# Key tiles alternated between the two row halves of the array, biases loaded by one transfer, the second branch's stacks issued later

## What was changed

1. Tile k of the keys goes to row half k % 2 in the scores, and the value columns follow it. The maxima take the other half than the scores of their step, so the two maxima of one pair lie in different row halves; each pair then covers one 512-key chunk of each half.
2. The biases of q and k come by one transfer instead of eight.
3. The matmuls that sum the recurrence's states are interleaved with the first branch's value projection.
4. For the second branch, ScalarE writes the projection once (float32), and GpSimd makes the high part from it, which ScalarE made before; GpSimd also takes over the wait for the first stacks.
5. The second branch's keys are stacked two units later, behind the row transfers of that unit; its queries are stacked one head at a time between the pieces of the feed-forward weights.

```diff
+def tile_of(k):
+    return k % HALVES, k // HALVES
+
+def half_of(m):
+    return (m + LEAD + 1) % HALVES
...
-                h = n - OCH * H + H - 2
+                h = n - OCH * H + BATCH
                 if 0 <= h < H:
                     sp.wait_ge(parts_ready, 2 * QK_CHUNKS)
-                    sp.wait_ge(act_full, ACT_AT["score", step_of(n - 2, NT - 1)] + 1)
+                    sp.wait_ge(act_full, ACT_AT["score", step_of(OCH * H - H + h, NT - 1)] + 1)
                     for half in (1, 0):
                         stack_keys(sp, h, half)
...
                 for i in range(V_TILES):
+                    if with_states:
+                        sum_states(t0 + i)
...
-                half, t, kc = 1 - j // HALF_TILES, j % HALF_TILES // 2, m % 2
+                half, t, kc = half_of(m), j // 2 % TC, j // 2 // TC
+                side = m % 2
...
-                done = nc.tensor.matmul(banks[:, kc, :], qs[row:row + MAX_ROW, h, q0:q0 + T],
+                done = nc.tensor.matmul(banks[:, side, :], qs[row:row + MAX_ROW, h, q0:q0 + T],
                                         ks[row:row + MAX_ROW, h, kc * C:(kc + 1) * C], start=True, stop=True)
...
-                row, key = SIDE * (k // HALF_TILES), k % HALF_TILES * T
+                half, tile = tile_of(k)
+                row, key = SIDE * half, tile * T
...
-                    col = ((quad * QUAD + j) * H + h) * VW
+                    half, tile = tile_of(quad * QUAD + j)
+                    col = ((half * HALF_TILES + tile) * H + h) * VW
...
             def take_qk(branch, i):
-                if i == 0:
-                    for h in range(H):
-                        wait_stacked(act, h, branch)
-                else:
+                if i:
                     act.wait_ge(parts_ready, branch * QK_CHUNKS + i)
-                bank = full(("qk", branch, i))
-                bias, _ = high_qk(bank, branch, i)
-                nc.scalar.activation(qk_f[:, :], bank[:, :], ACT.Identity, bias=bias).then_inc(act_read, 1)
+                nc.scalar.activation(qk_f[:, :], full(("qk", branch, i))[:, :], ACT.Identity,
+                                     bias=bias_of(branch, QK_ORDER[i][0])).then_inc(act_read, 1)
...
-            for h in range(H):
-                act.dma_start(bqk[h:DH:H, :, :], a["bias_qk"][h * DK:(h + 1) * DK, :, :]).then_inc(bias_loaded, 16)
+            act.dma_start(bqk[:, :, :], a["bias_qk"].rearrange("(h d) b x -> d h (b x)", h=H)).then_inc(bias_loaded, 16)
...
                 pool.wait_ge(act_read, ACT_AT["qk", 1, i] + 1)
+                nc.gpsimd.tensor_copy(part_of[x][0][:, cols], qk_f[:, :]).then_inc(hi_made, 1)
+                pool.wait_ge(hi_made, QK_CHUNKS + i + 1)
                 nc.gpsimd.tensor_tensor(part_of[x][1][:, cols], qk_f[:, :], part_of[x][0][:, cols].bitcast(F32), ALU.subtract
                                         ).then_inc(parts_ready, 1)
...
             for k, (_, dst, at) in enumerate(ff_pieces):
+                pool.wait_ge(act_full, ACT_AT["score", step_of(OCH * H - H + k, NT - 1)] + 1)
+                stack_queries(pool, k, later_queries[k])
...
-            for h in range(H):
-                pool.wait_ge(act_full, ACT_AT["score", step_of(OCH * H - H + h, NT - 1)] + 1)
-                stack_queries(pool, h, later_queries[h])
```

More of the change, by code:

```diff
@@ L92, in block @@
             into.append(("split", (m - 1) // MAX_JOBS))
-    run_in.append(("states",))
+    run_in.append(("take_states",))
     for m in range(LEAD):
@@ L144, in attention @@
         xs = sb("x_smooth", [DH, S])
-        mpart = [sb(f"max_part{i}", [T, TC, HALVES]) for i in range(2)]
+        mpart = [sb(f"max_part{i}", [T, TC, KEYS // C]) for i in range(2)]
         mneg = [sb(f"max_neg{i}", [T, TC], F32R) for i in range(2)]
@@ L296, in project_qk, with project_v @@
                                         start=True, stop=True)
-            def project_v(branch, t0):
+            def project_v(branch, t0, with_states=False):
                 banks = dve_banks(("v", branch, t0))
                 for i in range(V_TILES):
+                    if with_states:
+                        sum_states(t0 + i)
                     last = nc.tensor.matmul(banks[:, i // TC, i % TC * DH:(i % TC + 1) * DH],
@@ L309, in max_scores @@
                 j = m % MAX_JOBS
-                half, t, kc = 1 - j // HALF_TILES, j % HALF_TILES // 2, m % 2
+                half, t, kc = half_of(m), j // 2 % TC, j // 2 // TC
+                side = m % 2
                 if j == 0 and c == 0:
                     wait_stacked(pe, h, branch + 1)
-                if kc == 0:
+                if side == 0:
                     banks = dve_banks(("max", m // 2))
@@ L317, in max_scores @@
                 q0, row = c * C + t * T, SIDE * half
-                done = nc.tensor.matmul(banks[:, kc, :], qs[row:row + MAX_ROW, h, q0:q0 + T],
+                done = nc.tensor.matmul(banks[:, side, :], qs[row:row + MAX_ROW, h, q0:q0 + T],
                                         ks[row:row + MAX_ROW, h, kc * C:(kc + 1) * C], start=True, stop=True)
-                if kc:
+                if side:
                     done.then_inc(dve_full, 1)
@@ L397, in turn_first, with sum_states @@
                 last.then_inc(dve_full, 1)
[L399 to L405, removed]
+            def sum_states(c):
+                if c == 0:
+                    pe.wait_ge(holt_loaded, 6 * 16)
+                    nc.tensor.matmul(p_av[0:2 * NT, 0:DH], carry[:, :], first[:, :], start=True, stop=False)
+                last = nc.tensor.matmul(p_av[0:2 * NT, 0:DH], lout[:, c, :], hx[:, c, :], start=False, stop=(c == NT - 1))
+                if c == NT - 1:
+                    last.then_inc(states_summed, 1)
             def level_of_states(i):
@@ L436, in _ @@
             jobs = {"max": max_scores, "o_sum": sum_quads, "o_tok": outputs_to_tokens,
-                    "o_feat": outputs_to_features, "project": project_out, "v": project_v, "y_turn": turn_first, "level_states": level_of_states, "levels": levels, "turn": levels_to_tokens, "states": sum_states,
+                    "o_feat": outputs_to_features, "project": project_out, "v": project_v, "y_turn": turn_first, "level_states": level_of_states, "levels": levels, "turn": levels_to_tokens,
                     "qk": lambda branch, i: project_qk(act_bank(("qk", branch, i)), branch, i).then_inc(act_full, 1)}
@@ L453, in _ @@
             for t0 in range(0, NT, V_TILES):
-                project_v(0, t0)
+                project_v(0, t0, with_states=True)
             pe.wait_ge(parts_ready, QK_CHUNKS)
@@ L480, in full @@
                 return p_act[ACT_AT[job] % SCORES]
[L482 to L486, removed]
+            bias_of = lambda branch, x: bqk[:, branch, "qk".index(x):"qk".index(x) + 1]
             def take_qk(branch, i):
-                if i == 0:
-                    for h in range(H):
-                        wait_stacked(act, h, branch)
-                else:
+                if i:
                     act.wait_ge(parts_ready, branch * QK_CHUNKS + i)
-                bank = full(("qk", branch, i))
-                bias, _ = high_qk(bank, branch, i)
-                nc.scalar.activation(qk_f[:, :], bank[:, :], ACT.Identity, bias=bias).then_inc(act_read, 1)
+                nc.scalar.activation(qk_f[:, :], full(("qk", branch, i))[:, :], ACT.Identity,
+                                     bias=bias_of(branch, QK_ORDER[i][0])).then_inc(act_read, 1)
             def take_sums(b):
@@ L531, in _ @@
             jobs = {"o_sum": take_sums, "o_feat": take_features, "qk": take_qk, "levels": take_levels,
-                    "turn": take_turned, "states": take_states}
-            for h in range(H):
-                act.dma_start(bqk[h:DH:H, :, :], a["bias_qk"][h * DK:(h + 1) * DK, :, :]).then_inc(bias_loaded, 16)
+                    "turn": take_turned, "take_states": take_states}
+            act.dma_start(bqk[:, :, :], a["bias_qk"].rearrange("(h d) b x -> d h (b x)", h=H)).then_inc(bias_loaded, 16)
             act.wait_ge(zero_set, 1)
             nc.scalar.activation(o_rec[:, 0, :], o_rec[:, 0, :], ACT.Exp)
-            act.wait_ge(bias_loaded, 16 * H)
+            act.wait_ge(bias_loaded, 16)
             for i in range(QK_CHUNKS):
+                x, c = QK_ORDER[i]
                 act.wait_ge(qk_made, i + 1)
-                high_qk(p_act[i % SCORES], 0, i)[1].then_inc(hi_made, 1)
+                nc.scalar.activation(part_of[x][0][:, c * C:(c + 1) * C], p_act[i % SCORES][:, :], ACT.Identity,
+                                     bias=bias_of(0, x)).then_inc(hi_made, 1)
             for job in RUN_IN:
@@ L575, in take_max @@
                 n, j = m // MAX_JOBS, m % MAX_JOBS
-                half, t = 1 - j // HALF_TILES, j % HALF_TILES // 2
+                t, kc = j // 2 % TC, j // 2 // TC
                 pair = full(("max", m // 2))[:, :, :].rearrange("p a c -> p (a c)")
```

(9 more changed lines are left out.)

## What the kernel has to compute

```python
xh = x[:, :, :DH]                                   # x: 4 x 2048 x 256, DH = 128
x1 = layernorm(xh + mha(xh, wq1, ..., bo1), g1, be1)
xs = holt(x, 0.1, 0.1)                              # linear recurrence over the sequence
x2 = layernorm(xs[:, :, :DH] + mha(xs[:, :, :DH], wq2, ..., bo2), g2, be2)
y = concatenate([x1, x2], -1)
a = layernorm(y + relu(y @ w_ff1.T + b_ff1) @ w_ff2.T + b_ff2)
x = _layernorm(x + a)
x = _layernorm(x + moe(x))                          # 16 experts, top 4, and a shared one
# mha: 8 heads of 16; softmax(q k^T / 4) v, all of it in float32
```

## Where the time went without the edit

| | us |
|---|---|
| time, median of 3 runs | 677.43 (676.26 to 679.2) |
| time of the profiled execution | 676.39 |
| span of the slowest core (3), by the profile | 674.6 |
| spans of the other cores | 664.3 to 673.7 |
| TensorE busy | 627.7 (93%) |
| VectorE busy | 495.4 (73%) |
| ScalarE busy | 387.1 (57%) |
| GpSimd busy | 165.1 (24%) |

### One profiled run, no edit

One profiled execution on the slowest core, in us unless ns is written; L12 is line 12 of the kernel. 1 busy time (PEld: TensorE's weight loads), 2 busy tenths in 40 slices (PEclk: granted clock), 3 DMA queues, 4 the chain that ended last, 5 costly groups with the idle time before them and its releaser, 6 DMA issues. The chain is left out here.

```text
span 674.6 us, 10000 instructions; the slowest of 8 cores (664.3 to 674.6 us)
## 1 busy us (share of the span) xinstructions
PE 627.7 (93%) x3606; PEld 352.4 (52%) x3606; DVE 495.4 (73%) x665; ACT 387.1 (57%) x732; POOL 165.1 (24%) x202
## 2 busy tenths in 40 slices
PE   7999999999969999999999999899897898999995
PEld 3653333434423334333333333388886787788884
DVE  4568888877858897989978987277886859654444
ACT  3006887787747887878878878567442242222221
POOL 3995100010178430000000000220203523233330
PEclk9857999999979999999999999999898979999999
DMA  7554110000245321000000000192004231123210
GB/s 191 153 140 112 41 32 1 2 1 1 55 96 141 96 91 26 2 1 1 2 1 2 1 1 1 63 303 89 0 6 106 44 52 47 64 65 93 64 32 31
DMA packets 39864, 38.00 MB, mean 56 GB/s; under 512 B 24310, under 2 KB 28424, under 8 KB 39784
## 3 DMA queue, kind: packets, MB, share of 16 engines
q1 hardware_dynamic: 35544, 28.17, 16.0%
q0 software_dynamic: 4016, 9.19, 4.8%
q10 hardware_dynamic: 256, 0.00, 0.0%
HBM read 23.51 MB, written 1.11 MB: 37 GB/s over the span
## 5 line engine op out<-in xcount | busy, mean ns | idle before, releaser
L578 DVE TENSOR_REDUCE max_part<-p_pair 128x1 f32<-128x1024 f32 x256 | 305.1, 1220 | 65.9 <-PE p_pair L318 64.4
L555 ACT ACTIVATE prob<-p_score 128x512 f32<-128x512 f32 x512 | 270.7, 603 | 83.0 <-PE p_score L334 82.7
L318 PE MATMUL p_pair<-k_rows,q_rows 63*128 63x512 f32 x512 | 204.5, 475 | 11.4 <-DMA q_rows<-q_rows 5.3
L334 PE MATMUL p_score<-q_rows,k_rows 64*128 64x512 f32 x512 | 208.2, 464 | 1.6 <-ACT prob L555 1.6
L318 PEld LDWEIGHTS p_pair<-k_rows,q_rows 63*128 63x128 f32 x512 | 87.8, 193 | 182.1 <-ACT prob L555 129.9
L350 PE MATMUL p_av<-prob,v_ones 128*32 128x512 f32 x1024 | 138.1, 611 | 2.5 <-ACT prob L555 0.7
L334 PEld LDWEIGHTS p_score<-q_rows,k_rows 64*128 64x128 f32 x512 | 90.1, 187 | 14.9 <-ACT prob L555 11.5
L1346 DVE TENSOR_TENSOR act_lo<-gated,act_hi 128x512 fp32r<-128x512 f32 x52 | 51.2, 984 | 48.5 <-ACT act_hi L1235 48.1
L1250 ACT ACTIVATE gated<-p_unit 128x512 f32<-128x512 f32 x36 | 21.6, 599 | 107.8 <-PE p_unit L1045 85.4
L1627 POOL TENSOR_TENSOR gated<-gated,cw_all 128x512 f32<-128x512 f32 x32 | 44.9, 1404 | 112.7 <-ACT gated L1250 79.2
L1043 PE MATMUL p_unit<-h_feat,w_experts_high 128*128 128x512 f32 x144 | 58.8, 409 | 6.1 <-DVE gated L1338 6.0
(11 more groups left out here) (186 smaller groups left out, 697.3 us busy)
## 6 DMA issues: line engine op xcount, KB each, us to landing
cw_all<-cw_kept SPq DMA_DIRECT2D x32, 256.0 KB, 3.2
w_raw<-in_experts SPq DMA_DIRECT2D x17, 384.0 KB, 11.6
k_rows<-k_part SPq DMA_DIRECT2D x96, 64.0 KB, 2.3
q_rows<-y_feat POOLq DMA_DIRECT2D x96, 64.0 KB, 2.3
q_rows<-max_neg SPq DMA_DIRECT2D x128, 0.5 KB, 2.1
ff_raw<-in_ff POOLq DMA_DIRECT2D x8, 256.0 KB, 4.2
x_feat<-in_x_feat SPq DMA_DIRECT2D x4, 256.0 KB, 6.7
x_in<-in_x_own SPq DMA_DIRECT2D x2, 512.0 KB, 5.5
```

The lines of the kernel that those rows point to most:

```text
L318: done = nc.tensor.matmul(banks[:, kc, :], qs[row:row + MAX_ROW, h, q0:q0 + T], ks[row:row + MAX_ROW, h, kc * C:(kc + 1) * C], start=True, ...
L334: nc.tensor.matmul(bank[:, :], ks[row:row + SIDE, h, key:key + T], qs[row:row + SIDE, h, c * C:(c + 1) * C], start=True, stop=True).then_i ...
L555: nc.scalar.activation(prob[k // QUAD % 2][:, k % QUAD, :], bank[:, :], ACT.Exp, scale=1.0 / DK ** 0.5).then_inc(act_read, 1)
L578: nc.vector.reduce_max(mpart[n % 2][:, t, half:half + 1], pair, AX.X).then_inc(dve_read, 1)
```

## Forecast, written ahead of the run

It took attention's steady steps to be bound by a loop between ScalarE and TensorE. Gains of 7.2, 4.5, 1 and 2 us sum to 14.7 us, less a little for a longer low clock: 664 us, between 657 and 670.

## Timing with the edit

Change in run time: +0.51%.

| | before | changed |
|---|---|---|
| time, median of 20 runs, us | 677.3 | 680.91 |
| ratio to before, 95% interval | | 1.0051 (1.0035 to 1.0068) |
| time of the profiled execution, us | 676.39 | 679.73 |
| span of the slowest core by its profile, us | 674.6 | 677.9 |
| spans of the other cores, us | 664.3 to 673.7 | 660.7 to 676.9 |

A forecast was written before the change was run, and what follows sets the result against it.

The forecast's parts named there:

- Third, the start ... 1 us: At the start, the eight bias transfers hold ScalarE's first projection until 11.02 us; the next limit comes soon, so 1 us gained.
- The stall of unit 11, 7.2 us from later stacks: Second branch: later key stacks remove ScalarE's 5.9 us idle before unit 11, plus about 1.3 us of lower clock behind it.
- The run-in, 4.5 us from alternating halves: Maxima before the first score: pairs in different row halves run side by side, until VectorE's reductions bound it; 4.5 us gained.
- Six activations of ScalarE, 2 us: In attention's bound loop, ScalarE drops six activations of 0.68 us, partly hidden by TensorE's own projections; 2 us gained.
- The steady steps untouched: Attention's steady loop between ScalarE and TensorE, 2.62 us for four steps, should stay as it is with alternating tiles.
- The way to end slower: Second branch's later stacks arrive late or collide with row transfers; 6 us stalls at three or more units, about 682 us.

## Looking back

### Why the prediction was wrong

It said 664 us (657 to 670) and faster with 0.93; the changed kernel took 680.9 us, against 677.3 before, a ratio of 1.0051 (1.0035 to 1.0068).

**The main cause.** The state sums of the recurrence, interleaved tile by tile with the first branch's value projection, delayed the first maximum on the slowest core from 24.5 to 40.4 us. That gave back more than the 12.6 us which the other parts won on that core. With the sums alone put back behind the projection the kernel took 663.3 us (ratio to before 0.9779, 0.9731 to 0.9827). On core 3 the first maximum came at 23.0 us there and at 40.4 us in the changed kernel. Three parts make up nearly all of these 17.4 us: 3.6 us of waiting, 4.8 us from the alternation at the full clock, and 8.9 us more because the stretch ran at the low clock.

- *Alternation.* A state sum writes 32 columns of the array (128*32 in the rows), a value tile 128. In blocks, one sum and one tile take 0.46 us at the full clock, in turns 0.75 us, so the stretch of 16 takes 12.5 us and not 7.7. The interleaving alone, put into the kernel before, made it 5 us slower (682.7 us against 677.5, ratio 1.0089, 1.0048 to 1.013). The Trainium skill says why this may be ("TensorEngine Tiling (Array Packing)", Key Properties): changing the tiling mode, and not just the tile, drains TensorE. The trace agrees in the cost: with the same matmuls in another order there are 30 more changes between the forms, and the stretch is 4.8 us longer, about 0.15 us for each. That it is a drain no run shows; the change of output bank that comes with each turn was not tested apart.
- *The wait.* The sums need transfers that land at 17 us, and the value projection, which doesn't need them, now stood behind them: TensorE idled 3.56 us from 13.57 us on. With this wait put ahead of the projection, but no alternation, the kernel took 667.9 us, 4.6 us more than the 663.3 without it.
- *The low clock.* In the changed kernel the granted clock was 0.50 (1.2 GHz) on five of eight cores, from within that wait or from up to 2.45 us behind it, and stayed there through the interleaved stretch, which took 19.5 to 21.3 us instead of 12.5. With the biases by eight transfers again, so that the projections ended later and the idle time fell ahead of them, all eight cores ran the stretch at the full clock and the time was 672.7 us, 8 us less than the changed kernel. With the wait but no alternation the clock fell on four cores, but came back within 6 us of the end of the wait. The long low stretch ahead of the first maximum came only where the wait stood directly ahead of the alternation. Why the clock did not come back while the two forms alternated is open.

**The steps of the prediction.**

- *"Third, the start ... 1 us": this step failed.* It took the start's only change to be the biases' transfer. ScalarE's first projection was indeed taken earlier, at 6.92 instead of 11.02 us on core 3, and with the sums behind the projection the first maximum came 2.3 us earlier than before (23.1 against 25.4 us, medians of the cores). The interleaving, which the diff shows, had no term at all in the sum, nor had the new place of the wait for the recurrence's transfers. In place of 1 us won stood 15.9 us lost on the slowest core. Even the bias transfer, right by itself, made the changed kernel 8 us slower: on core 3 TensorE reached the sums 3.56 us before their transfers, and from that wait on the clock was low.
- *The stall of unit 11, 7.2 us from later stacks: right.* SyncE sends the rows at 187.47 us, directly after their maxima, the 5.90 us of idle time are gone; first to last score fell from 380.1 to 373.4 us. With the sums behind the projection and the stacks early again the kernel took 672.6 us instead of 663.3. These 9.3 us are more than 7.2, but not all of them are this stall: six of its eight cores also waited 2.0 to 6.1 us near 60 us for rows of an early unit, a wait that two cores of the 663.3 us kernel had too (3.40 and 2.63 us); on the two others the scores took 7 to 8 us longer than the 373.3 us of a core with neither wait.
- *The run-in, 4.5 us from alternating halves: right, and somewhat small.* Four maxima took 1.22 us instead of 2.07 at the low clock, the run-in went from 26.2 to 20.6 us, and with the halves put back and the sums behind the projection the kernel took 669.3 instead of 663.3 us: 6.0 us. The Trainium skill says ("TensorE: Matmul & The Clock Gate", Part 3, The mechanism) that matmuls at different row positions of the array run concurrently. The trace agrees: 1.22 us for four in different halves, 2.07 us for four in the same.
- *Six activations of ScalarE, 2 us: this step failed too, the term was nothing.* A projection still stretches its group of four steps to 3.68 us, from 107.22 to 110.90 us before and from 118.32 to 122.00 us after. TensorE's projection (1.12 us) sets it; ScalarE's second activation ran beside what followed. Counted from this group on, the sixteen steps at each of the six projections take 77.8 to 77.9 us together, on every core of both kernels. With the halves as before, the sums behind the projection and the rest of the change, first to last score is 372.8 us in the median of the cores, 7.5 us less than the 380.3 of before: that is the stall, and leaves nothing for this term.
- *The steady steps untouched: right.* Four steps take 2.62 us with either arrangement of the halves; ScalarE's idle time of 0.56 us before each four exponentials is there in both.
- *The way to end slower*, late or colliding stacks at 682 us: the time came close to that number, but the stacks had no part in it.

Without the interleaving the time was 663.3 us, where the sum said 664. That is partly luck: the 2 us that were not there are made up by the run-in and the start, which gave more than their terms.

### What to carry to other kernels

Before summing what a change wins, give every hunk (separate piece) of the diff a term, and look first at those that add a wait or reorder matmuls: here one unpriced hunk outweighed 14 us of gains. Interleave matmuls only where their forms on the array agree or TensorE is not what the next stage waits for, and put work that needs a late transfer behind the work that does not. When cores of one execution differ by 17 us, as here, compare their clocks by windows before anything else: the slowest core makes the time.

### What the runs showed of the hardware

- Turns between a 128*128 and a 128*32 matmul (rows * columns of the array), each with 128 moving columns in float32, took 0.75 us a pair at the full clock, against 0.46 us in blocks; at the low clock 1.29 us.
- The granted clock was 0.50 while TensorE was busy without a gap: in the changed kernel's interleaved stretch (10.00 us busy of 10.00), and in the kernel before through its run-in, on core 3, from about 31 us into its first unit (5.00 us busy of each 5.00 from 31 to 51 us). Being busy, as the profile counts it, did not keep or bring back the full clock.
- An earlier start can be slower: one bias transfer instead of eight brought ScalarE's first projection forward by 4.1 us, and with the interleaved sums behind it the kernel took 680.9 us instead of 672.7.
